# Wave attention in row tiles with two POOL masks an element, and constant products on PE in the pauses of the norms

**Profiler page.** How to read it: one execution, slowest core, us unless ns; L and a number is a source line. 1 busy time by engine, 2 the same in 40 slices (tenths; PEclk the granted TensorE clock), 3 DMA queues, 4 the chain that set the end, 5 groups by cost and what they waited for, 6 DMA issues and landing times.

```text
span 1061.1 us, 17680 instructions
## 1 busy us (share of the span) xinstructions
PE 782.0 (74%) x6301; PEld 512.8 (48%) x6301; DVE 639.3 (60%) x1780; ACT 324.1 (31%) x741; POOL 269.9 (25%) x377
## 2 busy tenths in 40 slices
PE   5542594657667420399578789999998997977997
PEld 3432482233244420277345546666664664645664
DVE  4563016977756665133568787777677667975444
ACT  3100242954402410122134322222223981521221
POOL 1014252751093002322216400000003652710000
PEclk9665696977998755599888899999999898988999
DMA  9320231000000110231100101111110000000110
GB/s 369 140 80 25 79 102 35 2 2 0 0 1 1 45 75 15 75 105 53 53 1 2 32 22 38 37 37 37 37 30 31 3 3 1 3 1 23 38 30 28
DMA packets 26677, 44.85 MB, mean 42 GB/s; under 512 B 3632, under 2 KB 21424, under 8 KB 25584
## 3 DMA queue, kind: packets, MB, share of 16 engines
q1 hardware_dynamic: 24432, 39.44, 11.1%
q0 software_dynamic: 2176, 4.49, 1.3%
HBM read 34.41 MB, written 9.51 MB: 41 GB/s over the span
## 4 chain that ended last, share of the span: by engine, by line
PE 57%; DVE 17%; POOL 9%; DVEq 5%; issue 5%; ACT 4%; DMA 2%; ACTq 0%; POOLq 0%; SPq 0%
PE ps L295 52%; POOL sent L788 3%; PE ps L281 3%; DVE big L1581 2%; POOL big L1639 2%; PE ps L1301 2%; DVE stats L257 2%; DVEq L1578 2%; POOL work L1140 2%; POOL big L1127 1%; DVEq L1588 1%; DVE e L1963 1%; POOL work L1642 1%; DVE moments L260 1%; DMA v<-sent 1%
## 5 line engine op out<-in xcount | busy, mean ns | idle before, releaser
L295 PE MATMUL ps<-xnt,slots 128*128 128x512 f32 x424 | 203.2, 605 | 0.3 <-DVE k L2191 0.2
L295 PEld LDWEIGHTS ps<-slots,big 128*128 128x128 f32 (+1 forms) x1168 | 150.7, 191 | 57.2 <-issue 40.0
L295 PE MATMUL ps<-slots,big 128*128 128x128 f32 (+1 forms) x1168 | 154.4, 279 | 7.2 <-DVE big L2085 4.1
L275 POOL TENSOR_TENSOR rstd<-variance,minus_half 128x4 f32<-128x4 f32 x30 | 30.7, 1024 | 381.8 <-DVE variance L262 381.8
L295 PEld LDWEIGHTS ps<-xnt,slots 128*128 128x128 f32 x424 | 74.6, 195 | 58.3 <-issue 56.4
L1898 ACT ACTIVATE work<-ps 128x512 f32<-128x512 f32 x72 | 43.0, 597 | 146.8 <-PE ps L295 146.8
L995 DVE SCALAR_TENSOR_TENSOR x<-ps,gcol,x 128x128 f32<-128x128 f32 x288 | 81.0, 343 | 6.7
L281 PE MATMUL ps<-cfs,marked 128*128 128x128 f32 x104 | 29.3, 435 | 73.6 <-DVE marked L267 73.6
L295 PE MATMUL ps<-big,work 64*128 64x256 f32 (+2 forms) x256 | 64.1, 514 | 21.1 <-POOL work L1642 11.9
L2085 DVE TENSOR_TENSOR big<-work,ps 128x512 f32<-128x512 f32 x72 | 49.5, 687 | 46.0 <-ACT work L1898 45.6
L281 PEld LDWEIGHTS ps<-cfs,marked 128*128 128x128 f32 x104 | 17.9, 176 | 84.2 <-DVE marked L267 78.7
(11 more groups left out here) (334 smaller groups left out, 1453.5 us busy)
## 6 DMA issues: line engine op xcount, KB each, us to landing
slots<-in_l2f SPq DMA_DIRECT2D x36, 192.0 KB, 2.4
slots<-in_l1f SPq DMA_DIRECT2D x8, 768.0 KB, 4.4
slots<-in_l0f SPq DMA_DIRECT2D x8, 514.0 KB, 4.0
slots<-in_l3f SPq DMA_DIRECT2D x17, 192.0 KB, 2.4
made<-slots SPq DMA_DIRECT2D x2, 1024.0 KB, 15.4
et<-made SPq DMA_DIRECT2D x16, 128.0 KB, 2.6
v<-sent SPq DMA_DIRECT2D x6, 260.0 KB, 3.7
sent<-slots SPq DMA_DIRECT2D x1, 1300.0 KB, 14.6
```

The source lines that it names most:

```text
L275: pool.tensor_tensor(rstd[:, 4 * h:4 * h + 4], variance[:, 4 * h:4 * h + 4], minus_half[:, 4 * h:4 * h + 4], ALU.pow).then_inc(rstd_ready, 1)
L295: return pe.matmul(o, lhs, rhs, start=start, stop=stop)
```

**Starting point.**

| | us |
|---|---|
| median of 3 runs (lowest to highest) | 1065.31 (1064.19 to 1065.55) |
| the profiled execution's own time | 1062.95 |
| its span in the trace | 1061.1 |

**Task.**

```python
x = x + _L0_xattn_ref(_layernorm(x), ctx, ...)      # 12 sublayers in all: cross attention,
x = x + _L0_attn_ref(_layernorm(x), ...)            # linear attention,
x = x + _L0_ffn_ref(_layernorm(x), ...)             # routed experts, ...
...
# L1 attention ("wave"), 16 heads of 8, 16 elements of 64 positions:
q_norm = _l2norm(jnp.sin(q_f * t_pos + q_p))
k_norm = _l2norm(jnp.sin(k_f * t_pos + k_p))
inter = jnp.einsum('bhtw,bhsw->bhts', q_norm, k_norm) * iscale
inter = inter * causal
attn = inter / num_attended
out = jnp.einsum('bhts,bhsd->bhtd', attn, v)
out = out.transpose(0, 2, 1, 3).reshape(B, T, C) @ Wo + bo
x = x + out
hpre = _layernorm(x, ln2_g, ln2_b) @ W1 + b1
...
```

**Modification.** The wave attention splits the 128 feature rows into two tiles of 64: `wave_pair` takes two pairs in place of four, one POOL operation of 256 columns makes `moving` and one makes `still`, the scores are four products of 64 rows and 128 columns, into two banks, the weighted products take c outside g, and the loops over elements are written out instead of run as a hardware loop. PE also multiplies constants into bank 7, which nobody reads (`pe_idle_work`), in the pauses of eleven norms and at six places of the linear attention and one of each routed feed-forward. In these pauses the products come after a wait for a signal of the norm or for none.

```diff
     c["head_of_four"] = (p[:, None] // HD % 4 == np.arange(4)[None, :])
-    c["wave_pair"] = (p[:, None] // (2 * W) == np.arange(4)[None, :])
+    c["wave_pair"] = (p[:, None] // (2 * W) % 2 == np.arange(2)[None, :])
     c["wave_parity"] = (p[:, None] // W % 2 == np.arange(2)[None, :])
...
-        def pe_turn(pe, m, src):
+        def pe_idle_work(pe, count, width=512):
+
+            for _ in range(count):
+                pe.matmul(bank(7)[:, 0:width], cstb("identb"), cstb("causal")[:, 0:width], start=True, stop=True)
+
+        def pe_turn(pe, m, src, norm=None, pauses=None):
+            if norm is not None:
+                for signal, value, count in [(None, 0, 8)] if pauses is None else pauses:
+                    if signal is not None:
+                        pe.wait_ge(signal, value)
+                    pe_idle_work(pe, count)
+                pe.wait_ge(stats_ready, 2 * norm + 1)
+                pe_idle_work(pe, 4)
             for t in range(T):
...
                     last.then_inc(turned, 1)
+                elif norm is not None and t < 4:
+                    pe_idle_work(pe, 1, 128)
...
-        def pe_project(pe, n, stage, m):
+        def pe_project(pe, n, stage, m, norm=None, pauses=None):
             if stage == 0:
...
                 pe_keys(pe, n, stage)
-            pe_turn(pe, m, xn)
+            pe_turn(pe, m, xn, norm, pauses)
             pe.wait_ge(k_ready, 4 * n + 4)
...
             c = 2 * n
-            pe_project(pe, c, stage, m)
+            if n:
+                pe_project(pe, c, stage, m, 9, [(x_done, 6, 6)])
+            else:
+                pe_project(pe, c, stage, m)
             if n:
...
         def pe_la(pe, stage, m):
-            pe_turn(pe, m, xn)
+            pe_turn(pe, m, xn, 1)
             pe.wait_ge(w_loaded[stage], 16)
...
                     last.then_inc(la_kv, 1)
+            pe_idle_work(pe, 9)
+            pe.wait_ge(la_feat, 1)
+            pe_idle_work(pe, 3)
+            pe.wait_ge(la_neg, 2)
+            pe_idle_work(pe, 4)
+            pe.wait_ge(la_feat, 2)
+            pe_idle_work(pe, 4)
             pe.wait_ge(la_feat, 3)
...
             last.then_inc(la_sum, 1)
+            pe_idle_work(pe, 12)
             pe.wait_ge(la_kvm, 1)
...
             last.then_inc(la_ctx, 1)
+            pe_idle_work(pe, 7)
             pe.wait_ge(la_div, 1)
...
             n = r.n
+            pe.wait_ge(rt_sent, 256 * (n + 1))
+            pe_idle_work(pe, 5)
             for g in range(r.groups):
...
         def pe_f0(pe, stage, m):
-            pe_turn(pe, m, xn)
+            pe_turn(pe, m, xn, 3, [(None, 0, 7), (stats_ready, 5, 5), (stats_ready, 6, 5), (rstd_ready, 6, 10), (x_done, 2, 5)])
             pe_route(pe, m, stage, "l0f_wg", 8)
...
         def pe_l1x(pe, stage, m):
-            pe_project(pe, 1, stage, m)
+            pe_project(pe, 1, stage, m, 4, [(x_done, 3, 6)])
             pe.wait_ge(v_ready, 4)
...
             n = {7: 1, 10: 2}[st]
-            pe_turn(pe, m, xn)
+            pe_turn(pe, m, xn, {7: 10, 10: 13}[st])
             pe.wait_ge(w_loaded[st], 16)
...
-            def step(b, s):
-                waitfrom(pool, ha_score, base("score", st), b - 1)
-                for hf in range(2):
-                    pool.tensor_tensor(moving[:, s, 256 * hf:256 * hf + 256].rearrange("p (i t) -> p i t", t=L),
-                                       seq(waves[:, hf, :], b, L).unsqueeze(1).to_broadcast([128, 4, L]),
-                                       cst("wave_pair").unsqueeze(2).to_broadcast([128, 4, L]), ALU.mult)
-                    last = pool.tensor_tensor(still[:, s, 128 * hf:128 * hf + 128].rearrange("p (j t) -> p j t", t=L),
-                                       seq(waves[:, 2 + hf, :], b, L).unsqueeze(1).to_broadcast([128, 2, L]),
-                                       cst("wave_parity").unsqueeze(2).to_broadcast([128, 2, L]),
-                                       ALU.mult)
-                last.then_inc(ha_in, 1)
-            rounds(pool, step, 0)
+            for b in range(B):
+                s = b % 2
+                if b >= 2:
+                    pool.wait_ge(ha_score, base("score", st) + b - 1)
+                pool.tensor_tensor(moving[:, s, 0:256].rearrange("p (f i t) -> p f i t", f=2, t=L),
+                                   waves[:, 0:2, L * b:L * b + L].unsqueeze(2).to_broadcast([128, 2, 2, L]),
+                                   cst("wave_pair").unsqueeze(1).unsqueeze(3).to_broadcast([128, 2, 2, L]), ALU.mult)
+                pool.tensor_tensor(still[:, s, 0:256].rearrange("p (f j t) -> p f j t", f=2, t=L),
+                                   waves[:, 2:4, L * b:L * b + L].unsqueeze(2).to_broadcast([128, 2, 2, L]),
+                                   cst("wave_parity").unsqueeze(1).unsqueeze(3).to_broadcast([128, 2, 2, L]),
+                                   ALU.mult).then_inc(ha_in, 1)
...
             st = 4
-            pe_turn(pe, m, xn)
+            pe_turn(pe, m, xn, 6, [(None, 0, 8), (stats_ready, 11, 5), (rstd_ready, 12, 6)])
             pe.wait_ge(w_loaded[stage], 16)
...
-            def step(b, s):
-                if has(b, 0):
-                    pe.wait_ge(ha_in, base("in", st) + b + 1)
-                    waitfrom(pe, ha_less, base("less", st), b - 1)
-                    for hf in range(2):
-                        last = mm(pe, bank(s)[:, 256 * hf:256 * hf + 256], still[:, s, 128 * hf:128 * hf + 128],
-                                  moving[:, s, 256 * hf:256 * hf + 256])
-                    last.then_inc(ha_score, 1)
-                if has(b, 2):
+            def scores(b):
+                s = b % 2
+                pe.wait_ge(ha_in, base("in", st) + b + 1)
+                if b >= 2:
                     pe.wait_ge(ha_less, base("less", st) + b - 1)
-                    pe.wait_ge(ha_val, base("val", st) + b - 1)
-                    waitfrom(pe, ha_at, base("at", st), b - 3)
+                for hf in range(2):
+                    for r in range(2):
+                        last = mm(pe, bank(2 * s + r)[:, 128 * hf:128 * hf + 128],
+                                  still[64 * r:64 * r + 64, s, 128 * hf:128 * hf + 128],
+                                  moving[64 * r:64 * r + 64, s, 128 * hf:128 * hf + 128])
+                last.then_inc(ha_score, 1)
+
+            def weighted(b):
+                s = b % 2
+                pe.wait_ge(ha_less, base("less", st) + b + 1)
+                pe.wait_ge(ha_val, base("val", st) + b + 1)
+                if b >= 2:
+                    pe.wait_ge(ha_at, base("at", st) + b - 1)
+                for c in range(2):
                     for g in range(4):
-                        for c in range(2):
-                            i = 2 * g + c
-                            last = mm(pe, bank(4 + s)[32 * g:32 * g + 32, 0:64],
-                                      values[:, s, 128 * c + 32 * g:128 * c + 32 * g + 32],
-                                      exps_t[:, s, 64 * i:64 * i + 64], start=(c == 0), stop=(c == 1))
-                    last.then_inc(ha_av, 1)
-            rounds(pe, step, 2)
+                        i = 4 * (g % 2) + 2 * (g // 2) + c
+                        last = mm(pe, bank(4 + s)[32 * g:32 * g + 32, 0:64],
+                                  values[:, s, 128 * c + 32 * g:128 * c + 32 * g + 32],
+                                  exps_t[:, s, 64 * i:64 * i + 64], start=(c == 0), stop=(c == 1))
+                last.then_inc(ha_av, 1)
+
+            for b in range(B + 2):
+                if b < B:
+                    scores(b)
+                if b >= 2:
+                    weighted(b - 2)
             pe_out_heads(pe, st, "l1a_wo", 2)
-            pe_turn(pe, m + 1, xn)
+            pe_turn(pe, m + 1, xn, 7)
             for c in range(4):
...
-            def step(b, s):
+            for b in range(B):
                 act.wait_ge(ha_av, base("av", st) + b + 1)
-                act.copy(seq(at, b, L), bank(4 + s)[:, 0:64]).then_inc(ha_at, 1)
-            rounds(act, step, 0)
+                act.copy(at[:, L * b:L * b + L], bank(4 + b % 2)[:, 0:64]).then_inc(ha_at, 1)
             act_turn(act, m + 1, bias("l1a_g2"), bias("l1a_be2"))
...
-            def step(b, s):
-                waitfrom(dve, ha_av, base("av", st), b - 1)
+            for b in range(B):
+                s = b % 2
+                if b >= 2:
+                    dve.wait_ge(ha_av, base("av", st) + b - 1)
                 make_values(dve, b, s, "value_wave")
                 dve.wait_ge(ha_score, base("score", st) + b + 1)
-                dve.tensor_tensor(exps_t[:, s, 0:512].rearrange("p (i t) -> p i t", t=L), banks(s, 1, L),
-                                  cst("wave_causal").unsqueeze(1).to_broadcast([128, 8, L]), ALU.mult).then_inc(ha_less, 1)
-            rounds(dve, step, 0)
+                dve.tensor_tensor(exps_t[:, s, 0:512].rearrange("p (r i t) -> p r i t", r=2, t=L),
```

(9 more changed lines are left out.)

**After the run.** The edit saved 2.3% of the run time.

| | before | after |
|---|---|---|
| median, us | 1065.31 | 1040.57 |
| lowest to highest, us | 1064.19 to 1065.55 | 1038.61 to 1043.52 |
| profiled execution's span, us | 1061.1 | 1036.8 |
| mean granted clock | 0.857 | 0.893 |

The ratio is 0.9772, with a 95% interval of 0.9757 to 0.9787: 24.7 us faster. In a later series of five runs the same kernel took 1038.33 us against 1065.59 us (0.9740, 0.9722 to 0.9758).

The account below looks back on a forecast made before the run. The prediction took POOL to bound the wave attention and PE at half clock the work after norms. It summed 1065.3 - 9.5 - 20 + 1 to about 1037 us, 8 times in 10 between 1023 and 1051.

Parts of the forecast that it names:

- The wave attention is bound by POOL; 0.6 us off each of 16 elements, -9.5 us: Wave attention: POOL, never idle, drops from four masks to two of 256 columns, saving 0.6 us per element, -9.5 us.
- The estimate of 1.45 us an element: Wave attention: two masks take 1.39 us by their mean; DVE's two operations and PE's shorter products should fit in about 1.45 us.
- 30 us of half-clock work could go, two thirds of it will, -20 us: After norms: about 60 us of PE chain work at half clock; full clock would remove 30 us, two thirds taken, -20 us.
- Three pieces at half clock: Wave's projections and two feed-forwards: 4, 6.9 and 6.84 us lie at half clock; at full clock half of it would go.
- The products lie in idle time; +1 us for late turns: Constant products on PE lie mostly in idle time; PE's turns may start late here and there, +1 us.
- The sum, 28.5 us faster: Whole kernel: 1065.3 - 9.5 - 20 + 1, about 1037 us.
- The strongest way to the other side, 1080 us with a clock that doesn't rise: Products run at half clock, delay turns 1 us at some fifteen places, masks save nothing: 1080 us; chance of slower 0.04.

**Why the prediction was right, and where its sizes were off.**

The main cause of the measured 24.7 us is two things. First, POOL's masks set the pace of the wave attention, and with 512 instead of 768 columns an element it takes 11.0 us less: alone that part made the kernel 11.4 us faster, and with the third mask of 256 columns put back the elements took 8.1 us more. Second, constant products on PE in the pauses hold its clock at 2.4 GHz, so that work behind the pauses no longer runs at 1.2 GHz: alone they made the kernel 21.5 us faster, and on top of the first part they are worth 13.3 us, in the trace (24.3 less 11.0) as by the medians (24.7 less 11.4).

- *The wave attention is bound by POOL; 0.6 us off each of 16 elements, -9.5 us.* Right in its mechanism, a little small: in the steady part an element starts every 1.32 us instead of 2.05, and the stretch is 11.0 us shorter. The estimate of 1.45 us an element left room for DVE and PE that wasn't needed: 1.32 us is what POOL's two masks take, 1.40 us summed, as they overlap a little. They have as many columns, and their means are 611 and 786 ns. Both lie beside DVE's spread of the values, an operation with two inputs in SBUF. The mask that is under way when the spread starts keeps its 611 ns, while the spread takes 760 ns instead of 426; the mask that starts during the spread takes 792 ns. The Trainium skill, GPSIMD Engine Reference, section 1, says that POOL shares its SBUF interfaces with VectorE, with contention when a DVE instruction has two SBUF inputs; the trace agrees, and a mask beside DVE's causal mask alone, which reads PSUM, keeps 608 ns (in the kernel with a third mask).
- *30 us of half-clock work could go, two thirds of it will, -20 us.* This is the term that was mis-sized: 13.3 us in the trace of the kernel with both parts, though 18.0 us in the trace and 21.5 us by the medians with the products alone. PE's busy time at half clock, summed over each trace, was 149 us before the change, 112 us after it and 91 us with the products alone. The products did hold the clock in the pause of the wave's first norm (1.00 at 226 to 234 us; before the change it had fallen to 0.50 in that pause). In the linear attention the gain was full: 4.3 and 5.1 us, in two traces. These two pieces of its chain of waits before are 2.08 and 2.21 us after:

```profile
43.66 3.78 PE ps L295 x32
51.27 3.55 PE ps L295 x32
```

- *Three pieces at half clock, 4 us of the wave's projections, 6.9 us in the third feed-forward and 6.84 us in the last, would lose half at full clock, and two thirds of that in fact.* The step failed at one of them altogether. The wave's projections kept 8.81 of 8.96 us: the clock, held through the pause, fell to half at about 235 us, when the turns in front of them began. The third feed-forward got 2.2 us shorter, as reckoned, but only 0.4 us with a third mask in the wave attention and all the products. In the last one the piece gave 0.7 us where 2.3 were reckoned and its stretch 0.8 us, against 2.4 us with the products alone and in both traces without the products of the routed feed-forwards.
- *The products lie in idle time; +1 us for late turns.* No such cost came out. At nine of the eleven norms the first turn starts no later than before the change, 0.2 us after the start of the last power on POOL. In the L1 and the L2 cross attention it starts 0.6 and 0.9 us later, but the eighth turn ends no later after that power than before the change.
- *The sum, 28.5 us faster.* Measured were 24.7, and 24.3 in the trace. It came out near because the misses partly cancel: 6.7 us too much for the clock, 1.5 us too little for the wave attention and 1 us for a cost that didn't show.
- *What the prediction didn't have: the clock can also fall elsewhere.* With the work moved in time, some stretches found the half clock that had been at full clock before. The second self attention's elements took 2.7 us longer in both traces of the changed kernel. Its stretches after:

```profile
868.00:872.00 4.00, 2.48 (x20) 1.78 (x20) 3.60 (x4) 0.00 (x0) 0.32 (x1) 1.00 0.00 0
872.00:876.00 4.00, 3.67 (x18) 2.04 (x18) 3.19 (x6) 1.50 (x3) 3.76 (x8) 0.61 0.00 2
876.00:880.00 4.00, 4.00 (x46) 2.51 (x44) 2.32 (x5) 2.20 (x4) 0.59 (x2) 0.54 0.01 4
880.00:884.00 4.00, 4.00 (x86) 2.75 (x84) 3.50 (x7) 1.80 (x3) 2.98 (x7) 1.00 0.00 0
```

and before, at the same work (the first stretch is the one with little for PE):

```profile
896.00:900.00 4.00, 2.21 (x16) 0.89 (x12) 3.86 (x4) 0.63 (x1) 1.95 (x4) 1.00 0.01 2
900.00:904.00 4.00, 4.00 (x59) 2.76 (x58) 3.77 (x7) 2.75 (x6) 3.22 (x7) 1.00 0.00 0
```

PE is as idle before, busy for 2.21 of 4 us against 2.48, and yet the clock stays at 1.00 there, while after the change it is 0.61 and 0.54 for eight microseconds. And the same kernel, run twice, differed by 3.1 us in the return of rows of one feed-forward and by 3.4 us in that of the other. The Trainium skill, TensorE: Matmul & The Clock Gate, Part 1, says that the window in which the chip judges PE's activity runs freely and that the point of the rise differs from run to run of the same kernel; the trace agrees, by these two executions: behind the second scatter the clock rose about 15.6 us after the first product in one and about 8.7 us in the other. Why the losses in the L3 cross attention (1.0 us) and in the second self attention (2.7 us) came in all traces of kernels with both parts, and not to that size with the products alone (1.3 us gained and 1.1 lost) or with the wave attention alone (0.6 and 1.4 lost), stays open.
- *The strongest way to the other side, 1080 us with a clock that doesn't rise:* in none of the runs.

**What to carry to other kernels.**

Where a helper engine never waits, count its columns: a mask over a tile that is contracted in two halves can be half as wide, and the gain is the saved time times the number of elements. Filling an engine's pauses to hold its clock pays only as the work behind the pause lies on the chain and the clock is still up when it begins; look at the clock of each such stretch rather than multiply all half-clock work by a share. Changes worth 3 us in such a stretch need several traces, since one kernel differs from itself by as much.

**What the runs showed of the hardware.**

At the wave's first norm the clock fell behind a pause in which PE was never idle for long: from 226 to 234 us it worked in bursts with gaps of 0.7 to 1.3 us between them, and the granted clock was half from about 235 us on, 0.57 and 0.58 over the next two stretches of 4 us. In the second routed feed-forward, where rows come back by DMA, the first products began at 413.6 us and the clock rose only at about 429 us, with pauses of up to 0.9 us on the way; in another execution of the same kernel it rose at about 425.5 us, though the products there began 3.2 us later.

POOL's masks and DVE's spread of the values, both of 256 columns, hold each other up in the changed kernel. With no mask under way the spread took 426 ns; started 0.13 us after a mask, it took 760 ns and that mask its usual 610 ns. A mask started in the last 0.32 us of a spread took 792 ns. Where the mask started about 0.01 us after the spread, the spread kept its 426 ns and the mask took about 885 ns.
